# Layer-1 attention's norm moved into the second down projection of layer 0, with its first weights fetched there, and a new order of norm steps in two stages

### Which function is being tuned?

```python
x = x + L0_attn(layernorm(x))   # causal, weights (1 + q.k/4 + (q.k)^2/32) / their sum; 16 heads
x = x + L0_ffn(layernorm(x))    # silu(x Wg) * (x Wu), then Wd; hidden 3072, int weights / 127
x = x + L1_attn(layernorm(x))   # blocks of 64: previous, own and next block, plus global blocks 0 and last
x = x + L1_ffn(layernorm(x))    # ternary w1, depthwise conv over tokens, silu, ternary w2; hidden 4096
# layernorm(x) = (x - mean) / sqrt(var + 1e-5) over the 1024 features of a token
```

### Which lines change?

- Layer-0 attention: the order of a tile's steps becomes Y(ti-1), W(ti,0), W(ti,1), Q(ti-2), N(ti). The three later weight loads wait until the last quarter of x has landed.
- Layer-0 feed-forward: the second down projection carries the norm of layer-1 attention, in the order Y(ti-1), D(ti), Q(ti-2), N(ti), and writes `lnT`. Its transposes take turns in the ring of four PSUM buffers. GpSimd fetches the first weights of layer-1 attention (q and k of the first two head pairs, the first half of v) once the background work on the ternary weights is over.
- Layer-1 attention: its own norm and these three loads are gone; its tiles are given fixed places; `vv` is laid out by halves.

```diff
@@ a0_order @@
     def finish(ti):
-        out.extend([("W", ti, 0), ("W", ti, 1), ("N", ti)])
         if ti >= 1:
-            out.extend([("Y", ti - 1), ("Q", ti - 1)])
+            out.append(("Y", ti - 1))
+        out.extend([("W", ti, 0), ("W", ti, 1)])
+        if ti >= 2:
+            out.append(("Q", ti - 2))
+        out.append(("N", ti))
...
-    return units, out + [("Y", NT - 1), ("Q", NT - 1)]
+    return units, out + [("Q", NT - 2), ("Y", NT - 1), ("Q", NT - 1)]
@@ emit_l0attn, gpsimd @@
+                g.wait_ge(l_x[3], 16)
                 for q in range(1, 4):
                     g.dma_start(w0[:, q, :, :], w0_d[q, :, :, :]).then_inc(wq[q], 16)
@@ f0_order @@
-        out += [("D", ph, ti) for ti in range(NT)]
-    return out
+        for ti in range(NT):
+            if ph == 1 and ti >= 1:
+                out.append(("Y", ti - 1))
+            out.append(("D", ph, ti))
+            if ph == 1 and ti >= 2:
+                out.append(("Q", ti - 2))
+            if ph == 1:
+                out.append(("N", ti))
+    return out + [("Q", NT - 2), ("Y", NT - 1), ("Q", NT - 1)]
@@ emit_l0ffn @@
+        lsc = place(nc, p + "lsc", 28, [128, 2, D], BF16)
...
+        N = norm_state(nc, es, p + "n")
...
-                g.memset(onesf[:, :], 1.0).then_inc(cst, 1)
+                g.memset(onesf[:, :], 1.0)
+                g.memset(N.rstd[:, NT:NT + 1], LN_EPS)
+                g.drain().then_inc(cst, 1)
...
+                g.wait_ge(s_q, F0_BG)
+                for i in range(2):
+                    g.dma_start(wqk[:, i, :, :, :], wqk_d[i, :, :, :, :]).then_inc(w_qk[i], 16)
+                g.dma_start(wv[:, :, :], wv_d[0, :, :, :]).then_inc(w_v, 16)
@@ emit_l0ffn, tensor @@
+                    elif it[0] == "Q":
+                        k = slot[it]
+                        release(t, k - 4)
+                        norm_pe_transpose(t, N, lsc, ident, as_tiles(R[:, k % 4, 0:512]), it[1])
@@ emit_l0ffn, scalar @@
+                    elif it[0] == "N":
+                        if it[1] == 0:
+                            s.wait_ge(cst, 1)
+                        norm_act_rstd(s, N, it[1], it[1], 1)
+                    elif it[0] == "Q":
+                        k = slot[it]
+                        norm_act_evac(s, N, lnT, as_tiles(R[:, k % 4, 0:512]), it[1], it[1])
@@ emit_l0ffn, vector @@
+                    elif it[0] == "N":
+                        v.drain()
+                        norm_dve_stats(v, N, xs, it[1], it[1])
+                    elif it[0] == "Y":
+                        norm_dve_apply(v, N, xs, lsc, it[1], it[1])
@@ emit_l1attn @@
-        vv = sb("vv", [128, NT, D], BF16)
+        vv = place(nc, p + "vv", 0, [128, 2, NT, 512], BF16)
...
-                g.dma_start(wqk[:, 0, :, :, :], wqk_d[0, :, :, :, :]).then_inc(w_qk[0], 16)
-                g.dma_start(wv[:, :, :], wv_d[0, :, :, :]).then_inc(w_v, 16)
-                g.dma_start(wqk[:, 1, :, :, :], wqk_d[1, :, :, :, :]).then_inc(w_qk[1], 16)
                 g.dma_start(bo[:, :], bo_d).then_inc(s_bo, 16)
-                g.memset(rs[:, NT:NT + 1], LN_EPS)
...
-                        if kind == "q" and a == 0:
-                            for ti in range(4 * c, 4 * c + 4):
-                                ln_pe_transpose(t, L, lsc, ident, tps, ti)
-                            t.wait_ge(L.ev, 4 * c + 4)
...
-                    if it[0] == "P" and it[1] == "q" and it[2] == 0:
-                        c = it[3]
-                        ln_act_rstd(s, L, mv, rs, c, 4)
-                        for ti in range(4 * c, 4 * c + 4):
-                            ln_act_evac(s, L, lnT, tps, ti)
...
-                for ti in range(4):
-                    ln_dve_stats(v, L, xs, mv, st6, ti)
...
-                        if kind == "q" and a == 0:
-                            for ti in range(4 * c, 4 * c + 4):
-                                ln_dve_apply(v, L, xs, mv, rs, lsc, ti, 4)
-                                if ti + 4 < NT:
-                                    ln_dve_stats(v, L, xs, mv, st6, ti + 4)
```

More of the change, by code:

```diff
@@ L527, in f0_order, with emit_l0ffn @@
         out += [("G", ph, c, half) for c in range(12) for half in range(2)]
-        out += [("D", ph, ti) for ti in range(NT)]
-    return out
-def emit_l0ffn(nc, p, xs, lnT, wgu, wgu_d, w_gu, wd_d, w_d, t_d, acc, tsc):
+        for ti in range(NT):
[7 more added lines that the diff above has]
+    return out + [("Q", NT - 2), ("Y", NT - 1), ("Q", NT - 1)]
+def emit_l0ffn(nc, p, xs, ident, lnT, wgu, wgu_d, w_gu, wd_d, w_d, t_d, acc, tsc,
+               wqk, wqk_d, w_qk, wv, wv_d, w_v):
     order = f0_order()
@@ L539, in emit_l0ffn @@
     for it in order:
-        ring += [("G", gno[it]), ("U", gno[it])] if it[0] == "G" else [("D", dno[it])]
+        if it[0] == "G":
+            ring += [("G", gno[it]), ("U", gno[it])]
+        elif it[0] == "D":
+            ring.append(("D", dno[it]))
+        elif it[0] == "Q":
+            ring.append(it)
     slot = {x: n for n, x in enumerate(ring)}
@@ L573, in release @@
             kind, n = ring[k]
-            e.wait_ge({"G": s_si, "U": s_mu, "D": s_de}[kind], n + 1)
+            e.wait_ge({"G": s_si, "U": s_mu, "D": s_de, "Q": N.ev}[kind], n + 1)
         with nc.Block() as blk:
@@ L630, in _ @@
                             mm.then_inc((s_g, s_u)[x], 1)
-                    else:
+                    elif it[0] == "Q":
+                        k = slot[it]
+                        release(t, k - 4)
+                        norm_pe_transpose(t, N, lsc, ident, as_tiles(R[:, k % 4, 0:512]), it[1])
+                    elif it[0] == "D":
                         _, ph, ti = it
@@ L750, in a1_order, with emit_l1attn @@
     return out
-def emit_l1attn(nc, p, xs, ident, wqk_d, wv_d, wo_d, bias_d, bo_d):
+def emit_l1attn(nc, p, xs, lnT, ident, wqk, wqk_d, w_qk, wv, wv_d, w_v, wo_d, bias_d, bo_d):
     order = a1_order()
@@ L790, in sem @@
             return es.enter_context(nc.semaphore(p + name))
-        lnT = sb("lnT", [128, ND, T], BF16)
-        yT = sb("yT", [128, ND, T], BF16)
-        vv = sb("vv", [128, NT, D], BF16)
[L794 to L802, removed]
+        vv = place(nc, p + "vv", 0, [128, 2, NT, 512], BF16)
+        wo = place(nc, p + "wo", 32, [128, ND, D], BF16)
+        yT = place(nc, p + "yT", 80, [128, ND, T], BF16)
+        qT = place(nc, p + "qT", 112, [128, 2, T], BF16)
+        kT = place(nc, p + "kT", 120, [128, 2, T], BF16)
+        pp = place(nc, p + "pp", 128, [128, 2, 2, 384], BF16)
+        pt = place(nc, p + "pt", 131, [128, 2, 768], BF16)
+        gv = place(nc, p + "gv", 134, [128, D], BF16)
+        pr_ = place(nc, p + "pr", 136, [128, T], BF16)
         bo = sb("bor", [1, D], BF16)
@@ L808, in emit_l1attn @@
         rr = sb("rr", [128, 3, 2, 2], F32)
[L809 to L812, removed]
         sS = ps("S", [128, 2, 2, 512], F32)
@@ L817, in emit_l1attn @@
         tq = tb.bitcast(BF16)
-        tps = sS[:, :, 0, :].bitcast(BF16).rearrange("p a (j c) -> p a j c", j=ND)
-        L = LnSems(sem("st"), sem("rs"), sem("ap"), sem("tp"), sem("ev"))
         cst, s_bia, s_bo, s_b2 = sem("cst"), sem("bia"), sem("bo"), sem("b2")
-        w_qk = [sem(f"wqk{i}") for i in range(2)]
-        w_v, w_o = sem("wv"), sem("wo")
+        w_o = sem("wo")
         s_pj, s_pe, s_qe, s_gv = sem("pj"), sem("pe"), sem("qe"), sem("gv")
@@ L963, in _ @@
                         for h in range(2):
-                            a, vc = 64 * h, 128 * pr + 64 * h
-                            t.matmul(tb[a:a + 64, b % 2, 384 + 64 * u0:512], vv[:, m, vc:vc + 64],
+                            a, vh = 64 * h, 128 * (pr % 4) + 64 * h
+                            t.matmul(tb[a:a + 64, b % 2, 384 + 64 * u0:512], vv[:, pr // 4, m, vh:vh + 64],
                                      own[:, u0:2, a:a + 64], start=True, stop=False)
@@ L968, in _ @@
                             for h in range(2):
-                                a, vc = 64 * h, 128 * pr + 64 * h
-                                t.matmul(tb[a:a + 64, b % 2, 384:448], vv[:, m - 1, vc:vc + 64],
+                                a, vh = 64 * h, 128 * (pr % 4) + 64 * h
+                                t.matmul(tb[a:a + 64, b % 2, 384:448], vv[:, pr // 4, m - 1, vh:vh + 64],
                                          fl[:, a:a + 64], start=False, stop=False)
                         for h in range(2):
-                            a, vc = 64 * h, 128 * pr + 64 * h
-                            t.matmul(tb[a:a + 64, b % 2, 448:512], vv[:, (m + 1) % NT, vc:vc + 64],
+                            a, vh = 64 * h, 128 * (pr % 4) + 64 * h
+                            t.matmul(tb[a:a + 64, b % 2, 448:512], vv[:, pr // 4, (m + 1) % NT, vh:vh + 64],
                                      fl[:, 512 + a:576 + a], start=False, stop=False)
@@ L990, in _ @@
                             for h in range(2):
-                                a, vc = 64 * h, 128 * pr + 64 * h
```

(18 more changed lines are left out.)

### What did one profiled run look like?

One profiled execution on the slowest core, in us unless ns is written; L12 is line 12 of the kernel. 1 busy time (PEld: TensorE's weight loads), 2 busy tenths in 40 slices (PEclk: granted clock), 3 DMA queues, 4 the chain that ended last, 5 costly groups with the idle time before them and its releaser, 6 DMA issues. The chain is left out here.

```text
span 2492.1 us, 34819 instructions; the slowest of 8 cores (2476.6 to 2492.1 us)
## 1 busy us (share of the span) xinstructions
PE 2018.5 (81%) x12314; PEld 933.5 (37%) x12314; DVE 1164.5 (47%) x2056; ACT 1087.2 (44%) x1961; POOL 28.7 (1%) x72
## 2 busy tenths in 40 slices
PE   2688787887668999599984788877789289997999
PEld 1433333322223444244432344443444144434444
DVE  2322444523333552152224566666565758885442
ACT  1456555564331110011001377777663667884331
POOL 0000000000000000000000000000000000000000
PEclk8699988877788999799996888988889589998999
DMA  8000333330005771472001100000010122223222
GB/s 202 1 1 8 133 131 128 143 60 1 0 1 128 228 218 52 77 207 47 1 9 26 26 10 10 10 10 10 2 35 1 69 102 77 73 72 135 102 102 85
DMA packets 60071, 170.09 MB, mean 68 GB/s; under 512 B 3840, under 2 KB 36608, under 8 KB 48896
## 3 DMA queue, kind: packets, MB, share of 16 engines
q1 hardware_dynamic: 53536, 134.31, 15.7%
q0 software_dynamic: 6368, 33.56, 8.1%
HBM read 167.85 MB, written 33.55 MB: 81 GB/s over the span
## 5 line engine op out<-in xcount | busy, mean ns | idle before, releaser
L626 PE MATMUL f0R<-lnT,wgu 128*128 128x512 bf16 x1536 | 335.6, 382 | 27.5 <-DMA wgu<-f0wgu_d 27.5
L415 ACT ACTIVATE a0bq<-a0S 128x1024 bf16<-128x1024 f32 (+1 forms) x320 | 266.4, 895 | 186.3 <-PE a0S L340 186.0
L626 PEld LDWEIGHTS f0R<-lnT,wgu 128*128 128x128 bf16 x1536 | 151.2, 99 | 211.6 <-issue 33.0
L1274 PE MATMUL g1hp<-g1q1T,g1t 128*128 128x512 bf16 x1024 | 225.6, 381 | 6.0 <-DVE g1a L1394 4.5
L1298 PE MATMUL g1hp<-g1t,g1q1T 128*128 128x512 fp8e4 x1024 | 222.9, 381 | 1.8 <-ACT g1q1T L1349 1.8
L657 ACT ACTIVATE f0si<-f0R 128x1024 bf16<-128x1024 f32 x48 | 49.1, 1023 | 387.2 <-PE f0R L626 387.1
L357 PE MATMUL a0y<-a0bq,a0vv 128*64 128x512 bf16 (+3 forms) x640 | 134.0, 414 | 50.9 <-ACT a0bq L415 20.3
L1064 ACT ACTIVATE a1pt<-a1T 128x768 bf16<-128x768 bf16 (+2 forms) x152 | 118.3, 785 | 116.5 <-PE a1T L944 106.6
L676 DVE TENSOR_TENSOR f0hT<-f0si,f0R 128x1024 bf16<-128x1024 bf16 x48 | 58.6, 1222 | 225.7 <-PE f0R L626 225.7
L880 PE MATMUL a1pj<-a1lnT,a1wqk 128*128 128x512 bf16 x512 | 152.8, 455 | 5.8 <-ACT a1lnT L140 5.8
L1274 PEld LDWEIGHTS g1hp<-g1q1T,g1t 128*128 128x128 fp8e4 x1024 | 98.6, 98 | 132.8 <-issue 20.1
(11 more groups left out here) (189 smaller groups left out, 2988.5 us busy)
## 6 DMA issues: line engine op xcount, KB each, us to landing
a0wst<-g1w_d SPq DMA_DIRECT2D x32, 1024.0 KB, 5.3
f0wst<-g1w_d SPq DMA_DIRECT2D x32, 1024.0 KB, 6.2
hs_scr<-g1hsp SPq DMA_DIRECT2D x32, 512.0 KB, 3.2
g1q1T<-hs_scr SPq DMA_DIRECT2D x8, 2048.0 KB, 9.2
wgu<-f0wgu_d POOLq DMA_DIRECT2D x24, 512.0 KB, 6.5
xs<-x SPq DMA_DIRECT2D x4, 2048.0 KB, 37.7
t_scr<-f0wt SPq DMA_DIRECT2D x32, 256.0 KB, 2.7
g1t<-t_scr SPq DMA_DIRECT2D x2, 4096.0 KB, 12.8
```

What stands on the lines that cost most here:

```text
L415: s.activation(bq[:, u % 4, :, n0:512], sS[:, u % 2, :, n0:512], AF.Square).then_inc(s_sq, 1)
L626: mm = t.matmul(R[:, k % 4, 512 * n2:512 * (n2 + 1)], wgu[:, cc % 3, x, j, :], lnT[:, j, t0 + 512 * n2:t0 + 512 * (n2 + 1)], start=(j == 0 ...
L1274: mm = t.matmul(hc[:, c % 2, 512 * n4:512 * (n4 + 1)], t1[:, j, 128 * c:128 * (c + 1)], q1T[:, j, 512 * n4:512 * (n4 + 1)], start=(j == 0) ...
```

### How fast was the old version?

| what | value |
|---|---|
| time, median of 3 | 2496.49 us |
| the profiled execution's own time | 2493.66 us |
| its span on the slowest core (core 7) | 2492.1 us |
| spans of the 8 cores | 2476.6 to 2492.1 us |
| TensorE (matmul) busy | 2018.5 us, 81% |
| VectorE busy | 1164.5 us, 47% |
| ScalarE busy | 1087.2 us, 44% |
| GpSimd busy | 28.7 us, 1% |

### What was predicted before the run?

TensorE was taken to bound the second down projection and to wait for norms around it. Savings of 56 us at the boundary, 47 in layer-0 attention and 8 at the start sum to 111, giving 2385 us, between 2368 and 2408.

### What happened to the run time?

The edit saved 5.4% of the run time.

The kernel takes 2360.6 us (median of 4 runs), against 2495.36 us for the kernel before beside it (4 runs, 2492.76 to 2497.75). The ratio is 0.9457, with a 95% interval of 0.9439 to 0.9476: 135 us less, where 111 were forecast. In one of the four runs, and in some of most other kernels', the cores of one die ran at a lower clock and the kernel took longer; apart from the median of 2360.6 us, every time, ratio and row here leaves such runs or such cores out (this kernel: 2358.27 to 2361.38 us in three runs).

What follows compares the result with a forecast made beforehand.

Steps and rivals of the forecast that it cites:

- The failed step: End of layer-0 attention: denser work may bring the high clock back, new buffer waits may eat this; counted as nothing.
- the 47 us of waits: End of layer-0 attention: transposes wait 3.4 us per tile for the apply step, 50.6 us in all; about 47 go.
- The boundary: Second down projection to layer-1 attention's projections: norm and GpSimd's drain hold TensorE; 56 us saved.
- the fourth chunk of projections: Layer-1 attention's entry, kernel before: at 24.4 us per chunk, the fourth starts near 1411; after the change, 1356.
- The transposes in the down projection: Second down projection: grows by 16 tiles of transposes, about 10 us in all if they shrink with the clock.
- The last tile's norm: After the second down projection: the last tile's norm adds an estimated 7 us.
- the new block's start: Start of layer-1 attention: adds an estimated 5 us before the projections.
- the three chunks: Layer-1 attention's projections: three chunks before the fourth take 33 us.
- The start: Kernel start: first projections wait until 56.38 for a small load queued behind x; holding three weight loads saves 8 us.
- The way to the other side: Down and output projections: norm steps stall 32 tiles by 4 us, entry still costs 17; 2500 us; slower 0.02.

### Why the direction was right and the size too small

**The main cause.** Of the 132 us between the profiled executions (135 between the kernels' times), two stretches account for 118. At the end of layer-0 attention a new order of norm steps alone (the apply step of the tile before now ahead of a tile's output projection, the transposes later) took 61.9 us, 191.3 to 129.4. At the boundary to layer-1 attention, moving the norm into the down projection and fetching weights there took 61.9 us, less 5.8 by which the down projection grew: 56.1. In both places TensorE had waited for norm steps that could be done in the shadow of its matmuls; at the boundary some 11 us were the wait for GpSimd behind its loads. Run alone, the first part gave a ratio of 0.977, the second 0.979, and holding back three loads at the start 0.993.

**The failed step: the clock was counted as nothing.** The prediction said of the end of layer-0 attention that denser work might bring the high clock back but that new waits for buffers might eat it, and counted only the 47 us of waits. The waits for the applied norm fell by 48 us there (50.6 to 2.6), others grew by about 11 us (for the squares, the evacuations and the attention output after its division), so that 36.9 us of idle time went in all; and the clock, counted as 0, gave 25.0 us on top. The same 611 matmuls took 129.8 us of TensorE before and 104.8 after, since the granted clock rose from 0.80 to 0.86 while attention was still going on, and from 0.67 to 0.92 in the last four tiles, that is, from a mix of its two levels (1.2 and 2.4 GHz) with much of the lower to one with little of it. That the gap caused it was shown by putting eight useless matmuls into the 3.38 us wait of the last tiles, with the old order, which left 1.66 us of it idle: 16 matmuls of the projection then took 3.62 us instead of 6.05, and the tile 7.45 us instead of 10.24, with more work done. The Trainium skill states in "TensorE: Matmul & The Clock Gate", Part 1, that the low clock is the default and that activity releases it; the trace agrees, with 0.67 granted beside the gaps and 0.92 without them. The rows that should have carried this term were on hand in the trace of before: 16 matmuls of the output projection in 6.05 us, and 8 matmuls of the same size in the down projection in 1.89 us.

**The boundary came out right, in part by luck.** The waits were named rightly, and 56 us saved were forecast and 56.1 measured; but two errors in the sum cancel. The forecast let the fourth chunk of projections begin near 1411 us in the kernel before, by giving each chunk the 24.4 us of the first. It began at 1405.89, since the third took only 19.7: what there was to save was 5 us smaller. Against that, every new cost but one was smaller than forecast. The transposes in the down projection were put at 10 us and took 5.8: each tile's 8 take 0.45 us in the stream of matmuls, and 13 of the 16 tiles' lie in this stretch. The last tile's norm and the new block's start were put at 7 and 5 and took 9.8 together. Only the three chunks took 33.5 instead of 33. The fetch and the norm each count: with the weights fetched at the block's start again, the first projection came 21.2 instead of 9.8 us after the last matmul, and the kernel took 2373.75 and 2375.75 us, some 15 more.

**The start was undersized.** The forecast gave 8 us, from the first projections being released earlier by a small load queued behind x. What had waited were not their matmuls (the first began at 35.7 us before) but VectorE's evacuation of them. With the three weight loads held back, x lands within 34 us of its issue instead of 53, the small load no longer delays anything (first evacuation at 39.8 instead of 56.4 us), and the first score matmul comes 18.5 us earlier. Alone, the hold took the kernel to 2475.25 us, about 18 less. No row stood under the 8 us; the loads beside x had cost it 20 us. On the slowest core of the whole change only 13.2 of the 18.5 are left at the end of the attention, at a clock of 0.84 instead of 0.86 and with the same waits. No run shows that to be a cost of the change: with the hold alone, too, the stretch from the first score to the output projection took 453.3 to 461.2 us from core to core.

**The way to the other side** was that the norm steps stall each of 32 tiles by 4 us while the entry still costs 17. It did not occur: the denser down projection doesn't stall at all (TensorE busy 88.9 of 88.9 us), and the entry costs 4 to 5 us of waiting and not 17. Its price was also added up too low: 32 times 4 us on top of 2385 is 2513, and not 2500, even without the entry.

In sum, of the 132 us between the slowest cores of the two profiled executions: 111 forecast, plus 15 at the end of layer-0 attention, 5 at the start, and about 1 net in the rest (5.3 less in layer-1 attention, 2.3 more in the feed-forward, 2.0 more at the end). The 5.3 us, 428.2 to 422.9 at a clock of 0.87 instead of 0.85, are a matter of which core was the slowest: the one before had the longest layer-1 attention of its eight, which took 417.9 to 428.2 us, and after they took 422.6 to 429.1.

### What carries over to other kernels?

Where a helper engine's step sits ahead of TensorE, look at what is queued before it on its engine: moving one short instruction (here the apply step, 0.81 us) ahead of the next tile's evacuations, mean and variance took away 3.4 us per tile. When the trace shows the same matmuls at two speeds and the slow ones stand beside such gaps, count the clock as well as the gap: here it was worth 25 us beside 37. And weights for the next stage, or its norm, are worth moving to the last stretch of the stage before that has its engines free: at the block's start the loads cost about 11 us here and the norm about 51, and in the down projection both together cost 5.8. Before a change of a few us is explained, look at how far the same stretch differs between the cores of one execution: here that was 5 to 10 us in each attention stage.

### What did the runs show of the hardware?

- Filling a wait with useless matmuls made the kernel faster: 38.8 instead of 43.7 us for four tiles, with 32 matmuls of 512 columns more.
- A GpSimd drain behind weight loads holds up every engine that waits for it. Behind three loads of 512 to 1024 KB and one of 2 KB the first VectorE instruction came 14.2 us after the last memset (1305.19 to 1319.42); behind the 2 KB load alone it came 1.2 us after it (1242.18 to 1243.34). That small load took 14.7 us to land behind the large ones, and 1.7 us alone. In both kernels, and in the one with the fetch put back (11.4 us), the first VectorE instruction starts 0.2 to 0.4 us after it has landed. The Trainium skill, "DMA: Bandwidth & Descriptors", section "Anatomy of one DMA — SWDGE (gpsimd) path", gives about 2.0 us of fixed cost for a load on this path; the load alone, at 1.7 us, agrees with that roughly.
- A load of 0.5 KB queued behind four large ones on SyncE's queue held back the first evacuation until 56.4 us, and with less traffic beside it no longer did at 39.8 us.
